# Weighted one-hots of a graph layer's step: one comparison and one product instead of an operation per token

## What was changed

The weighing of a step becomes one comparison over all its tokens (n chunks x 4 tokens x 40 columns), a drain, and one product in place with the weights. The comparison stands ahead of the wait for the weights and ahead of a rider's own weighing.

```diff
             def weigh_(q):
+                c, n = SORTED + step_chunks[q][0], len(step_chunks[q])
                 need(eng, "wsum", q - 3)
+                hots = weighted[:, q % 3, 0:n, :, :].rearrange("p c j w -> p (c j) w")
+                eng.tensor_tensor(hots, iota1[:, 0:W].unsqueeze(1).to_broadcast([P, n * J, W]),
+                                  lane_dst[:, c:c + n, :].rearrange("p c j -> p (c j)").unsqueeze(2).to_broadcast([P, n * J, W]), ALU.is_equal)
                 need(eng, "weight", q)
                 if q in riders:
                     need(eng, "wsum", q - PLACES)
                     cell_weigh(riders[q], q)
-                for k, c in enumerate(step_chunks[q]):
-                    last = weigh(eng, weighted[:, q % 3, k, :, :], lane_dst[:, SORTED + c, :], weight[:, q % 4, k, :])
-                last.then_inc(done("weigh"), 1)
+                eng.drain()
+                eng.tensor_tensor(hots, hots, weight[:, q % 4, 0:n, :].rearrange("p c j -> p (c j)").unsqueeze(2).to_broadcast([P, n * J, W]),
+                                  ALU.mult).then_inc(done("weigh"), 1)
```

## What the kernel has to compute

```python
row, col = (edge_index[0], edge_index[1])
h_src = h[row]
ef = jnp.concatenate([h_src, h[col]], axis=1)
edge_weights = jax.nn.sigmoid(jax.nn.relu(ef @ We1 + be1) @ We2 + be2)[:, 0]
...
aggr = jax.ops.segment_sum(edge_weights[:, None] * h_src, col, num_segments=n)
gate = jax.nn.sigmoid(jnp.concatenate([h, aggr], axis=-1) @ Wg + bg)
h_new = gate * aggr + (1.0 - gate) * h
return _ln(h_new, g2, bt2)
```

## The kernel as it stood

| | |
|---|---|
| median of the runs | 2,035.52 us |
| profiled execution, its own time | 2,030.32 us |
| its span | 2,028.6 us |
| TensorE matmul busy | 1,668.6 us (82%) |
| VectorE busy | 1,708.7 us (84%), 4,602 instructions |
| ScalarE busy | 1,249.3 us (62%) |
| GpSimd busy | 1,376.8 us (68%) |
| mean granted TensorE clock | 0.9 of full speed |
| weighing (L575), 128x40 f32 | 1,128 instructions, 263.6 us busy |

### Its profile

The page is one execution under the profiler, slowest core; times in us unless marked ns, Lnnn a source line. Parts: engine busy times, 40 slices in busy tenths (PEclk is TensorE's granted clock), DMA queues, the critical chain, the costliest instruction groups (busy, mean ns, idle before and its releaser), DMA issues.

```text
span 2028.6 us, 42631 instructions
## 1 busy us (share of the span) xinstructions
PE 1668.6 (82%) x13458; PEld 1358.2 (67%) x13459; DVE 1708.7 (84%) x4602; ACT 1249.3 (62%) x3071; POOL 1376.8 (68%) x1415
## 2 busy tenths in 40 slices
PE   3899998777576679898898999889898889898880
PEld 3787777555465457676776877777777677787740
DVE  7877887596899658998988989889898898898866
ACT  1565565575555216767767767668776776666535
POOL 4564741167777777777777777777777777777736
PEclk9999998788798758989989889999999899999985
DMA  7888998416644455666666666776677677777502
GB/s 268 282 307 288 328 313 296 153 42 205 177 128 136 140 159 167 185 181 186 198 189 178 196 196 207 203 214 197 197 209 199 188 206 207 214 208 216 157 15 64
DMA packets 293404, 395.41 MB, mean 195 GB/s; under 512 B 73009, under 2 KB 195636, under 8 KB 293051
## 3 DMA queue, kind: packets, MB, share of 16 engines
q1 hardware_dynamic: 236559, 240.51, 37.6%
q0 software_dynamic: 54144, 147.92, 25.5%
q10 hardware_dynamic: 2476, 4.25, 0.6%
HBM read 377.32 MB, written 15.17 MB: 193 GB/s over the span
## 4 chain that ended last, share of the span: by engine, by line
PE 32%; DVE 29%; POOL 13%; issue 12%; DVEq 9%; DMA 2%; SPq 1%; ACT 1%; ACTq 0%; POOLq 0%
PE psum L530 10%; POOL x_rows L981 8%; DVE psum L569 7%; DVE weighted L575 6%; PE psum L580 3%; DVEq L1997 3%; DVE logit L571 3%; DVEq L570 3%; PE psum L1350 2%; PE psum L1462 2%; POOL late_gathers L981 2%; POOL ring L981 2%; PE psum L564 2%; PE psum L1463 2%; DVE sums L584 2%
## 5 line engine op out<-in xcount | busy, mean ns | idle before, releaser
L981 POOL DMA_INDIRECT x_rows<-src_table,lane_src x680 | 657.5, 967 | 216.9 <-issue 204.1
L584 DVE TENSOR_TENSOR sums<-sums,psum 128x128 f32 (+3 forms) x822 | 206.9, 252 | 176.3 <-issue 118.2
L1187 ACT ACTIVATE weight<-logit,be_all 128x8 f32<-128x8 f32 x216 | 64.9, 300 | 442.5 <-DVE logit L571 441.9
L569 DVE SCALAR_TENSOR_TENSOR psum<-psum,we_all 128x1024 f32<-128x1024 f32 x216 | 266.7, 1235 | 38.2 <-PE psum L564 36.0
L571 DVE TENSOR_REDUCE logit<-psum 128x8 f32<-128x1024 f32 x216 | 262.9, 1217 | 16.6 <-issue 0.8
L981 POOL DMA_INDIRECT late_gathers<-src_table,lane_src x224 | 217.4, 971 | 68.3 <-issue 68.3
L575 DVE TENSOR_SCALAR weighted<-iota,lane_dst,weight 128x40 f32<-128x40 f32 x1128 | 263.6, 326 | 0.0
L981 POOL DMA_INDIRECT ring<-src_table,lane_src x224 | 215.8, 963 | 68.2 <-issue 68.2
L530 PE MATMUL psum<-ring 128*64 128x128 f32 x3128 | 226.5, 289 | 34.2 <-issue 29.2
L1462 PE MATMUL psum<-ring,sums 128*128 128x128 f32 x1176 | 252.4, 298 | 0.0
L1463 PE MATMUL psum<-ring,sums 128*128 128x128 f32 x1176 | 239.1, 287 | 0.0
(11 more groups left out here) (262 smaller groups left out, 3420.7 us busy)
## 6 DMA issues: line engine op xcount, KB each, us to landing
ring<-in_edge_attr SPq DMA_DIRECT2D x195, 512.0 KB, 5.3
ring<-cell_table SPq DMA_DIRECT2D x145, 256.0 KB
ring<-rel_table SPq DMA_DIRECT2D x70, 512.0 KB
ring<-src_table SPq DMA_DIRECT2D x192, 128.0 KB
x_rows<-src_table,lane_src POOLq DMA_INDIRECT x680
ring<-dst_table SPq DMA_DIRECT2D x282, 32.0 KB
ring<-src_table SPq DMA_DIRECT2D x106, 64.0 KB
src_table<-ring SPq DMA_DIRECT2D x12, 512.0 KB, 2.9
```

The costliest lines, as they stand in the source:

```text
L569: eng.scalar_tensor_tensor(hid, hid, 0.0, wide["we2"][:, :].unsqueeze(1).to_broadcast([P, n, P]), ALU.max, ALU.mult)
L584: return eng.tensor_tensor(table[..., bass.ds(start, width)], table[..., bass.ds(start, width)], part, ALU.add)
L981: eng.indirect_dma_start(gathered(c)[:, j, :], None, src_table, bass.IndirectOffsetOnAxis(ap=lane_src[:, t:t + 1], axis=0)).then_inc(gathe ...
```

## On the chip

About level: a run takes 0.31% more time than it did.

The change made the kernel slower: 2,041.95 us against 2,035.91 us (medians of 37 runs each; the 2,035.52 us above are of the first 3), ratio 1.0031 with a 95% interval of 1.0024 to 1.0039. The forecast was 2,029.5 us, between 2,023 and 2,039.

A forecast was written before the change was run, and what follows sets the result against it. The prediction took GpSimd's indirect gathers to bound layer 2. Of some 60 us freed on VectorE only 6 to 7 us, mostly gather waits, would come back, giving about 2,029.5 us, between 2,023 and 2,039.

The forecast's parts named there:

- its strongest rival: Layer 2: new two-input f32 operations hold up gathers beside them; 15 us delay gives 2,043 us; slower by over 0.2%: chance 0.17.
- the indirect gathers bound layer 2: GpSimd, layer 2: 1,128 gathers at 1.25 us make 1,410 of 1,441 us; only 10.4 us waiting for TensorE's weighted sums.
- VectorE would be freed of some 60 us: VectorE weighing: 150 small steps save 0.12 us each, 66 large ones 0.64, together about 60 us, mostly off the path.
- the pause of a drain: VectorE, in the new weighing: a drain leaves a gap of 0.15 to 0.17 us.
- 6 to 7 us would come back: Layer 2: nearly all of 6 us of mid-layer gather waits, under 1 us at the start, some 0.5 us at the end.
- the price of a collision: Gathers beside new two-input f32 operations: one such gather still took 0.95 us, but that is one overlap.
- the other outcome: New operations delay the gather stream by 15 us in all, net 2,043 us; slower by over 0.2% had chance 0.17.
- The forecast's own sum: Layer 2's gather stream: 1,128 x 1.25 = 1,410 us of 1,441 us, with 10.4 us of waiting.

## Afterwards

### Why the forecast was wrong

The main cause: the two new operations each read two inputs from SBUF, and a gather that begins in the course of such an operation waits for its end (68 of 68 such gathers were longer than the median). The forecast had this as its strongest rival and gave it a chance of 0.17. The gathers set the pace of layer 2, one every 1.25 us for 1,441 us with only 10.4 us of waiting for others, so every delay of theirs reaches the end. With the same two operations reading one input each from PSUM, equally long on VectorE, the kernel took 2,028.14 us; with both inputs in SBUF it took 2,041.95, against 2,035.91 before. By the ratios (1.0031 and 0.9963) the second SBUF inputs cost 0.68%, 13.8 us, and everything else about the change gains 0.37%, 7.5 us (0.22 to 0.51%, 4.5 to 10.4 us). The net is the 6 us that were measured. The gathers' own times agree: what lies above their median grew from 23.7 us before to 36.4 with the change, and is 22.2 us with the inputs from PSUM.

- That the indirect gathers bound layer 2 was right. When the kernel left out the one-hots of all tokens but one of each step, VectorE's busy time fell by 182 us against before (1,708.7 to 1,526.9) and the kernel only by 0.41%, to 2,027.7 us.
- That VectorE would be freed of some 60 us, nearly all off the path, was right in kind and low in size. The old weighing was 263.6 us busy; the four groups of the new one are 161.6 us plus 16.4 us of gaps ahead of the product, so about 86 us came free. The forecast took 0.15 to 0.17 us for the pause of a drain, from other pairs of operations; ahead of the product it was 0.08. What became of the freed time is seen in VectorE's first operation on a step's hidden rows (L569), which waits for TensorE and that for gathered rows: 38.2 us idle ahead of it before, 129.6 us after.
- That 6 to 7 us would come back agrees with what the kernel shows once the collision is taken out: 7.5 us. It came where the forecast looked for it: the waits of the gathers for the weighted sums fell from 10.4 to 5.6 us with the change and to 3.3 us with the inputs from PSUM, and the three longest ones in the middle of the layer (4.8 us in all, at 1,535 to 1,630 us) are gone in both.
- The step that failed was the price of a collision. The forecast took it as nearly nothing because one gather beside a two-input f32 operation took 0.95 us, and gave the other outcome, a 15 us delay of the stream, a chance of 0.17. That one gather overlapped the operation by 0.36 us at its end: it had begun 0.59 us before the operation, and a gather that begins first isn't held up (with the change 25 beside the product alone took 945 to 955 ns), so it could show nothing of the price. The forecast's own sum showed that something was missing: 1,410 us for the gathers at their median and 10.4 us of waiting leave 21 us of the 1,441 unexplained. Nearly all of it is gathers over the median, up to 1,444 ns in the row that the forecast went by, 23.7 us above it in all. The same trace had the evidence of what lengthens them: of 122 gathers beside the sort row one-hots alone, an operation with two SBUF inputs too, 17 took over 1.0 us (mean 972 ns), and of 191 beside the old weighing alone, not one (946 ns). The old weighing read one tensor from SBUF and took its other two values as one number a partition; putting it into fewer, two-input operations replaced 263.6 us of an operation that leaves gathers alone by 160 us of a kind that doesn't. The measured 13.8 us are 9% of those 160 us.
- That it is the second SBUF input, and not more or less VectorE work, is shown by adding a third operation (a second comparison) to the change: read from SBUF twice it made 2,055.2 us, read from PSUM and SBUF 2,042.9 us, with the operation at 0.32 us for 160 columns in both.

The Trainium skill, page "SBUF — State Buffer", section "Who interferes with whom", says that a VectorE instruction with two SBUF inputs contends with a GpSimd instruction that reads SBUF, its second input coming through a read interface that the two engines share. The runs agree: 948 ns a gather beside the product with one SBUF input, 991 beside that with two. The same section of the Trainium skill reports a probe in which `tensor_tensor` didn't stall a DMA issued from GpSimd, and infers that this is because `tensor_tensor` takes only the read interface and descriptor generation needs the write interface; for these indirect gathers, whose indices lie in SBUF, the measurement says otherwise and decides. Whether it is the reading of the indices that waits was not tried apart. The same page of the Trainium skill, section "Summary: rules for kernel authors", says for two SBUF inputs that the second of the two to issue fully blocks until the first finishes. The trace agrees for gathers that came second: each of the 40 beside the product alone ended a fixed 0.82 us after the product did. A gather that came second lost nothing, though, where the product ended within 0.13 us of its start.

### What to carry to other kernels

Before fusing small VectorE operations into larger ones, look at what runs on GpSimd beside them and whether that sets the end; if it does, keep the new operations to one SBUF input (scalars a partition, or an input in PSUM), or expect each to hold up a gather that begins in its course. One SBUF input alone is not always enough: of 37 gathers of the kernel before that began in the course of a bf16 comparison with one number a partition (L1955), 32 were longer, though not one of 113 for the f32 weighing (L575); the difference wasn't tried apart. When a forecast rests on "they don't disturb each other", count all overlaps in the trace by operation and by which of the two began first, and compare means and tails, since a median (946 against 949 ns here) hides a collision that showed in 31 of 78 gathers. When an engine that isn't the bottleneck is made faster, price what its new instructions do to the one that is, and not only what they take off the other.

### What was not expected of the hardware

The end of layer 2 ran at a lower TensorE clock after the change, and in the faster kernel that reads PSUM lower still. The 10 us from the start of the last gather, busy us of TensorE matmul, its weight load, VectorE, ScalarE and GpSimd (number of instructions), then the granted clock, DMA share and GB/s; before, the change, the kernel with one SBUF input each:

```profile
1931.00:1941.00 10.00, 8.94 (x60) 8.16 (x58) 7.62 (x25) 0.87 (x3) 0.94 (x1) 0.83 0.09 26
```

```profile
1939.20:1949.20 10.00, 9.18 (x48) 8.06 (x46) 6.48 (x14) 0.87 (x3) 0.94 (x1) 0.64 0.09 27
```

```profile
1924.00:1934.00 10.00, 10.00 (x43) 8.97 (x43) 6.11 (x15) 0.88 (x3) 0.95 (x1) 0.50 0.09 27
```

The clock was granted at 0.83, 0.64 and 0.50 of 2.4 GHz, the last being the lower of its two levels. In the 20 us ahead of the last gather TensorE was busy for 15.6 us before and 12.7 us with the change, and in the change's trace VectorE stood idle for 6.9 us there, behind TensorE's matmuls on gathered rows (L564). From the start of the last gather to the end of the span it is 97.6 us before, 101.3 us with the change and 102.3 us with the inputs from PSUM: 4 to 5 us more in a stage that the change doesn't touch. That a faster VectorE is the reason isn't shown. With a third operation added that reads PSUM, VectorE was 1,669.9 us busy, not far below the 1,708.7 of before, and the clock was 0.50 and the stretch 103.3 us all the same. Each of these is read from one profiled execution.
